# The softmax shift as three bf16 parts instead of one fp32 row

**Profiler page.** One profiled execution on the slowest core, in us unless ns is written; L12 is line 12 of the kernel. 1 busy time (PEld: TensorE's weight loads), 2 busy tenths in 40 slices (PEclk: granted clock), 3 DMA queues, 4 the chain that ended last, 5 costly groups with the idle time before them and its releaser, 6 DMA issues.

```text
span 366.1 us, 11635 instructions
## 1 busy us (share of the span) xinstructions
PE 339.0 (93%) x3795; PEld 290.1 (79%) x3795; DVE 196.9 (54%) x632; ACT 207.6 (57%) x597; POOL 211.6 (58%) x359
## 2 busy tenths in 40 slices
PE   8769999999999999999987896999999999999990
PEld 8555677777776777767766795999999999999980
DVE  2155767787887787877765560144443344443420
ACT  1234777667677667678663201566666666666640
POOL 4875456768689799897536841144444444444431
PEclk9967999999999999999999998799999999999996
DMA  5999300000000000001100292011222112221100
GB/s 141 313 399 418 141 3 2 2 2 3 17 16 31 31 16 31 22 27 42 33 32 31 85 190 73 17 56 56 60 65 65 52 51 65 65 65 57 40 17 0
DMA packets 19161, 25.91 MB, mean 71 GB/s; under 512 B 3234, under 2 KB 14372, under 8 KB 19120
## 3 DMA queue, kind: packets, MB, share of 16 engines
q1 hardware_dynamic: 15760, 18.52, 15.7%
q0 software_dynamic: 2784, 6.32, 5.3%
q10 hardware_dynamic: 576, 0.53, 0.7%
HBM read 17.86 MB, written 7.95 MB: 70 GB/s over the span
## 4 chain that ended last, share of the span: by engine, by line
PE 80%; POOL 5%; issue 3%; DVE 3%; DMA 3%; ACT 2%; SPq 2%; POOLq 0%; ACTq 0%
PE bank L529 19%; PE bank L515 10%; PE bank L305 9%; PE bank L367 8%; PE bank L353 6%; PE bank L538 5%; PE bank L312 3%; PE bank L334 3%; PE bank L405 3%; POOL scratch L981 2%; PE bank L433 2%; PE bank L412 2%; DVE NM L693 2%; PE bank L325 2%; PE bank L406 2%
## 5 line engine op out<-in xcount | busy, mean ns | idle before, releaser
L693 DVE TENSOR_REDUCE NM<-bank 128x4 f32<-128x512 f32 x128 | 84.5, 675 | 26.7 <-PE bank L353 26.6
L568 ACT ACTIVATE Ex<-bank 128x512 f32<-128x512 f32 x128 | 70.5, 612 | 33.5 <-PE bank L312 33.5
L1021 POOL DMA_INDIRECT out<-OUT,G x39 | 38.7, 992 | 75.4 <-DVE OUT L896 73.7
L529 PE MATMUL bank<-H,W2s 128*128 128x128 f32 x624 | 77.6, 278 | 0.0
L529 PEld LDWEIGHTS bank<-H,W2s 128*128 128x128 f32 x624 | 74.4, 195 | 0.0
L880 DVE COPY Ws<-WAll 128x774 f32 x39 | 22.4, 573 | 83.7 <-PE bank L538 82.3
L656 ACT ACTIVATE H<-bank,Ws 128x128 f32<-128x128 f32 x78 | 28.7, 368 | 45.5 <-PE bank L529 45.5
L647 ACT ACTIVATE H<-bank,Ws 128x128 f32<-128x128 f32 x156 | 44.8, 368 | 5.8 <-PE bank L515 3.2
L515 PE MATMUL bank<-GT,Ws 128*128 128x128 f32 x312 | 42.6, 281 | 1.1 <-ACT GT L638 1.1
L515 PEld LDWEIGHTS bank<-GT,Ws 128*128 128x128 f32 x312 | 38.9, 196 | 1.7 <-ACT GT L638 1.7
L305 PE MATMUL bank<-Qm,Kf 32*128 32x512 f32 x256 | 39.1, 665 | 0.9 <-DVE NM L693 0.9
(11 more groups left out here) (103 smaller groups left out, 522.8 us busy)
## 6 DMA issues: line engine op xcount, KB each, us to landing
G<-scratch SPq DMA_DIRECT2D x39, 128.5 KB, 2.1
W2All<-in_w SPq DMA_DIRECT2D x8, 512.0 KB, 9.9
WAll<-in_wa SPq DMA_DIRECT2D x8, 387.0 KB, 9.4
Rows<-in_x SPq DMA_DIRECT2D x7, 256.0 KB, 6.0
ctxs<-in_ctxT SPq DMA_DIRECT2D x7, 256.0 KB, 6.1
scratch<-PadTile SPq DMA_DIRECT2D x5, 128.5 KB, 5.9
out<-OUT,G POOLq DMA_INDIRECT x39, 2.4
scratch<-PadTile ACTq DMA_DIRECT2D x4, 128.5 KB, 5.2
```

What stands on the lines that cost most here:

```text
L529: ins = mm(ps2[h][:, 0:P], W2s[:, u, f * D2 + h * P:f * D2 + (h + 1) * P], H1[:, u, f, :], start=(f == 0), stop=(f == 3))
L568: A(Ex[:, n % 2, t * 512:(t + 1) * 512], psT[t][:, :], ACT.Exp, scale=SCALE).then_inc(S["exp_done"], 1)
L693: V.tensor_reduce(NM[:, n % 2, 32 * t:32 * t + NJ], (psT[0], psT[1], psS[0], psS[1])[t][:, :].rearrange("p (a b) -> p a b", b=P), axis=AX. ...
L1021: G_.indirect_dma_start(out=out, out_offset=bass.IndirectOffsetOnAxis(ap=G[:, c % NG6, 2 * D:ROW].bitcast(I32), axis=0), in_=OUT[:, c % NU ...
```

**Old kernel.**

| | us |
|---|---|
| median of 3 runs | 362.89 (362.59 to 363.89) |
| the profiled execution's time | 367.94 |
| its span | 366.1 |
| TensorE matmul busy | 339.0 (93%) |
| ScalarE busy | 207.6 (57%) |
| VectorE busy | 196.9 (54%) |
| GpSimd busy | 211.6 (58%) |
| between 60 and 180 us: TensorE, VectorE busy of 120 | 118.13, 92.24 |

**Computes.**

```python
def reference(x, ctx, Wq, bq, Wk, bk, Wv, bv, Wo, bo, Wr, br, W1, b1, W2, b2, W3, b3):
    # x, ctx: (32, 128, 128) fp32; 16 heads of 8; 8 experts
    x = x + attention(layernorm(x), ctx, ctx)
    x = x + ffn(layernorm(x))
    return x

# attention
scores = einsum('bhqd,bhkd->bhqk', Q, K) * 8 ** -0.5
attn = softmax(scores, axis=-1)
out = einsum('bhqk,bhkd->bhqd', attn, V)      # then @ Wo.T + bo

# ffn: each token goes to the expert with the largest x @ Wr + br
h = gelu(x @ W1[e] + b1[e]); h = gelu(h @ W2[e] + b2[e]); y = h @ W3[e] + b3[e]
```

**Patch.** The maxima go to a tile of their own, and VectorE splits them in four instructions: round to bf16, subtract, round the rest to bf16, subtract again into bf16. The three parts stand side by side in `NMs`, twelve of each 32 columns. The transpose, the copy to `Sh` and the 16 shift matmuls are in bf16; each selector has ones in three rows instead of one, so that the fp32 accumulation adds the three parts. The transpose now waits for the last step of the split instead of the last maximum.

```diff
--- before.py
+++ after.py
@@ -102,9 +102,11 @@
             Km = sb("Km", [P, 2, NJ, T], where=att)
             Qm = sb("Qm", [P, 2, NJ, T], where=att)
             Vst = sb("Vst", [P, 2, 2, NH * VW], where=att)
-            NM = sb("NM", [P, 2, P], where=att)
-            RowOne = sb("RowOne", [P, NJ, P], where=att)
-            Sh = sb("Sh", [P, 2, P], where=att)
+            NM = sb("NM", [P, 2, NG, NJ], where=att)
+            NMs = sb("NMs", [P, 2, P], BF16, where=att)
+            IdB = sb("IdB", [P, P], BF16, where=att)
+            RowOne = sb("RowOne", [P, NJ, P], BF16, where=att)
+            Sh = sb("Sh", [P, 2, P], BF16, where=att)
             Ex = sb("Ex", [P, 2, NH * P], where=att)
             OTs = sb("OTs", [P, T], where=att)
             On = sb("On", [P, 2, D], where=att)
@@ -141,7 +143,7 @@
                 ln_stats ln_rstd xn_ready bias_added xnT_ps xnT_sb kf_ready q_ps q_ready km_ready qm_ready v_ps v_sb
                 s_ps max_done shT_ps shT_sb st_ps exp_done pv_ps ot_sb d_ps on_ready e_ps oT_sb f_ps x2_ready
                 ln2_stats ln2_rstd x2n_ready x2T_ps x2T_sb lg_ps lg_in onehot_ready rk_ps rk_in pos_ready scattered
-                c_ln c_ln2 c_rec c_lg c_at c_tab c_pow c_pow2 base_ready
+                c_ln c_ln2 c_sp split_done c_rec c_lg c_at c_tab c_pow c_pow2 base_ready
                 tables pad_in passed
                 g_ps g_sb w_ready w2_ready l1_ps h1_ready l2_ps h2_ready l3_ps xb_ready y_ready""".split():
             S[name] = sem(name)
@@ -309,9 +311,8 @@
                     for t in range(NG):
 
                         r = slice(32 * t, 32 * t + 32)
-                        ins = mm(psT[t][:, j * P:(j + 1) * P], RowOne[r, j, :].bitcast(F32R),
-                                 Sh[r, n % 2, :].bitcast(F32R), start=False, stop=(j == NJ - 1),
-                                 tile_position=(32 * t, 0))
+                        ins = mm(psT[t][:, j * P:(j + 1) * P], RowOne[r, j, :], Sh[r, n % 2, :],
+                                 start=False, stop=(j == NJ - 1), tile_position=(32 * t, 0))
                         if j == NJ - 1:
                             ins.then_inc(S["st_ps"], 1)
 
@@ -376,11 +377,11 @@
 
             def shift_t(n):
 
-                W(pe, "max_done", 4 * (n + 1))
+                W(pe, "split_done", n + 1)
                 W(pe, "ot_sb", n - 2)
                 if n < 3:
                     W(pe, "shT_sb", n)
-                nc.tensor.transpose(psX1[:, P:2 * P], NM[:, n % 2, :], ident).then_inc(S["shT_ps"], 1)
+                nc.tensor.transpose(psX1[:, P:P + P // 2].bitcast(BF16), NMs[:, n % 2, :], IdB[:]).then_inc(S["shT_ps"], 1)
 
             def bank_even(i):
 
@@ -559,7 +560,7 @@
 
             def shift_out(n):
                 W(act, "shT_ps", n + 1)
-                nc.scalar.copy(Sh[:, n % 2, :].bitcast(F32R), psX1[:, P:2 * P]).then_inc(S["shT_sb"], 1)
+                nc.scalar.copy(Sh[:, n % 2, :], psX1[:, P:P + P // 2].bitcast(BF16)).then_inc(S["shT_sb"], 1)
 
             def exponentials(n, t):
                 W(act, "st_ps", 4 * n + t + 1)
@@ -610,6 +611,7 @@
                     A(Qf[:, p % 2, :], psA[:, 0:T], ACT.Identity, bias=Bqkv[:, 0:1]).then_inc(S["q_ready"], 1)
 
             act.wait_ge(S["small_in"], 16)
+            nc.scalar.copy(IdB[:], ident)
             nc.scalar.copy(LtOne[:].rearrange("p a b -> p (a b)"), C[:, C_LT:C_LT + 2 * P]).then_inc(S["lt_ready"], 1)
             act.wait_ge(S["wqk_in"], 48)
             act.wait_ge(S["ones_ready"], 2)
@@ -675,7 +677,7 @@
         @block.vector
         def _(dve):
             V = nc.vector
-            done = {name: 0 for name in ("c_ln", "c_ln2", "c_lg", "c_at")}
+            done = {name: 0 for name in ("c_ln", "c_ln2", "c_lg", "c_at", "c_sp")}
 
             def did(name, ins):
 
@@ -688,11 +690,26 @@
 
             def maxima(n, t):
                 W(dve, "s_ps", 4 * n + t + 1)
-                if t == 0:
-                    W(dve, "shT_ps", n - 1)
-                V.tensor_reduce(NM[:, n % 2, 32 * t:32 * t + NJ],
+                V.tensor_reduce(NM[:, n % 2, t, :],
                                 (psT[0], psT[1], psS[0], psS[1])[t][:, :].rearrange("p (a b) -> p a b", b=P),
                                 axis=AX.X, op=ALU.max, negate=True).then_inc(S["max_done"], 1)
+
+            def split(n, step):
+
+                part = lambda k: NMs[:, n % 2, :].rearrange("p (t c) -> p t c", c=32)[:, :, k * NJ:(k + 1) * NJ]
+                if step == 0:
+                    W(dve, "max_done", 4 * (n + 1))
+                    W(dve, "shT_ps", n - 1)
+                    did("c_sp", V.tensor_copy(part(0), NM[:, n % 2]))
+                elif step == 1:
+                    again("c_sp")
+                    did("c_sp", V.tensor_tensor(NM[:, n % 2], NM[:, n % 2], part(0), op=ALU.subtract))
+                elif step == 2:
+                    again("c_sp")
+                    did("c_sp", V.tensor_copy(part(1), NM[:, n % 2]))
+                else:
+                    again("c_sp")
+                    V.tensor_tensor(part(2), NM[:, n % 2], part(1), op=ALU.subtract).then_inc(S["split_done"], 1)
 
             def norm_sums(i):
                 for m in first_norm(i):
@@ -832,11 +849,18 @@
                 norm_means(i)
                 if seq(i + 2):
                     maxima(i + 2, 3)
+                    split(i + 2, 0)
                 if rc is not None:
                     choice(rc, 4)
+                if seq(i + 2):
+                    split(i + 2, 1)
                 if pair_if(i, 5) is not None:
                     norm2_factors(pair_if(i, 5))
+                if seq(i + 2):
+                    split(i + 2, 2)
                 norm_factors(i)
+                if seq(i + 2):
+                    split(i + 2, 3)
 
             V.memset(Idle[:], 0.0).then_inc(S["idle_set"], 1)
             dve.wait_ge(S["small_in"], 16)
@@ -910,7 +934,7 @@
             G_ = nc.gpsimd
             half = C[:, C_HALF:C_HALF + 4]
 
-            G_.memset(NM[:], 0.0)
+            G_.memset(NMs[:], 0.0)
             G_.memset(Vst[:], 0.0).then_inc(S["ones_ready"], 1)
             pool.wait_ge(S["ones_ready"], 1)
             G_.memset(Vst[:].rearrange("p a b (h w) -> p (a b h) w", w=VW)[:, :, DH:DH + 1], 1.0).then_inc(S["ones_ready"], 1)
@@ -920,7 +944,7 @@
             G_.memset(PadTile[:, 2 * D:ROW].bitcast(I32), TOKENS).then_inc(S["const_zero"], 1)
             pool.wait_ge(S["small_in"], 16)
             for j in range(NJ):
-                G_.tensor_scalar(RowOne[:, j, :].bitcast(F32R), C[:, C_ONE:C_ONE + P], C[:, C_JROW + j:C_JROW + j + 1], 0.0,
+                G_.tensor_scalar(RowOne[:, j, :], C[:, C_ONE:C_ONE + P], C[:, C_JROW + j:C_JROW + j + 1], 0.0,
                                  op0=ALU.mult, op1=ALU.add)
             pool.wait_ge(S["tok_in"], 16)
             G_.tensor_copy(Rows[:, :, 2 * D].bitcast(I32), Tok[:]).then_inc(S["ones_ready"], 1)
@@ -1061,7 +1085,7 @@
     cst[:, C_ROUND:C_ROUND + NE] = REGION * np.arange(NE) - (P - 1)
     cst[:, C_ROW:C_ROW + NT] = P * np.arange(NT)
     cst[:, C_HALF:C_HALF + 4] = -0.5
-    cst[:, C_JROW:C_JROW + NJ] = (p[:, None] & 31) == np.arange(NJ)
+    cst[:, C_JROW:C_JROW + NJ] = ((p[:, None] & 3) == np.arange(NJ)) & ((p[:, None] & 31) < 3 * NJ)
     arrays = {
         "x": a["x"].transpose(1, 0, 2),
         "ctxT": a["ctx_1024"].transpose(2, 0, 1).reshape(D, TOKENS),
```

**Estimate beforehand.** The prediction took TensorE to bound the kernel where the change acts: 0.25 x 32 = 8 us saved, most lost in a wait on VectorE, about 1 us kept. It forecast 361.8 us, range 357.0 to 368.0.

**After the run.** Change in run time: +3.4%.

The changed kernel took 377.70 us, median of 6 runs (374.50 to 379.26), against 364.38 us for the kernel before (362.59 to 365.60, 6 runs): a ratio of 1.0337, 95% interval 1.0297 to 1.0377. By this ratio, an estimate from all the runs, the kernel is 12.3 us slower; the two medians alone differ by 13.3 us.

What follows compares the result with a forecast made beforehand.

Steps and rivals of the forecast that it cites:

- TensorE's saving: Attention stage: bf16 shift matmuls save 0.2 us a slot and the transpose half of 0.11 us; 8 us over 32 slots.
- The price of the split: Four dependent VectorE instructions a slot, 0.20 to 0.23 us apart, finish some 0.9 us after the last maximum.
- a loop of 5.78 us: Attention slot: split 0.95, transpose to first maximum 1.51, maxima with what stands between 3.32 us; last maxima already 5.78 apart.
- The wait of the transpose: With TensorE 0.2 us early, the transpose and all behind it wait for VectorE; most of the 8 us goes there.
- The other side: Dependent split steps take 0.3 us each, the loop is 0.2 us a slot longer, 369 us; slower by over 0.5%: 0.30.

**Why the prediction was wrong.**

The forecast was 361.8 us, between 357 and 368, most of TensorE's saving lost in a wait and about 1 us kept; the kernel took 377.7 us. In what follows, the split is the four new VectorE instructions of a sequence (its steps), and a slot is the time from one shift transpose to the next.

**The main cause.** Four dependent VectorE instructions now stand between the last maximum of a sequence and everything that TensorE needs next. With the split alone added to the kernel before, and nobody reading it, the kernel took 375.6 us against 363.0, a loss as large as the changed kernel's. Over half of the changed kernel's loss is GpSimd's work on SBUF beside it. A step took 0.17 us when GpSimd was quiet and 0.36 to 0.47 us in most cases beside its mask writes, so that ten of the 32 splits took 1.48 to 2.72 us instead of 0.84, and the ten slots that end with them hold 7.7 of the 9.4 us that the attention stage grew by. With three of the four key masks taken away the changed kernel's loss fell from 3.4% to 1.4%, while the same edit left the kernel before at 0.9979 of its time.

The stretch is the part that the forecast lacked, but it is not the whole cost of the split. Against the kernel with the bf16 path and no split (ratio 0.9825) the changed kernel lost some 19 us, and with one mask it still lost some 11 us. Part of that is the wait that the forecast had in its sum.

**TensorE's saving: right in mechanism, a little large.** Forecast were 8 us; with the bf16 path and no split the kernel gained 6.4 us (ratio 0.9825; 5.2 us by the medians). The shift matmuls added 0.22 us instead of 0.40 to the chain, the transpose 0.06 instead of 0.11: 0.23 x 32 = 7.4 us.

**The price of the split: the step that failed.** The forecast put the split at some 0.9 us in every slot (0.95 us of a loop of 5.78 us). Its source, "Dependent ones of that size follow each other at 0.20 to 0.23 us", was read after the attention stage, where GpSimd ran only an instruction that issues an indirect DMA, and applied to a place where GpSimd writes masks and normalised rows. Ten splits took 1.48 to 2.72 us instead. The trace of before had the warning. These are its timelines of GpSimd and of VectorE in another slot: the same kind of instruction, on two small tiles in SBUF, that takes 0.19 us in the quiet place takes 0.37 us while GpSimd scales rows of the normalisation.

```profile
167.06 0.87 POOL L975 TENSOR_SCALAR Rows<-Rows,nmean,rstd 128x128 f32<-128x128 f32 x2
```

```profile
167.60 0.37 DVE L752 TENSOR_TENSOR pick<-logit,best 128x32 f32<-128x32 f32 x1
```

And the timelines of GpSimd and of VectorE around 94 us show four key masks running across the end of the last maximum (93.69 + 0.66 = 94.35 us), just where the split was to be put:

```profile
93.87 1.85 POOL L954 TENSOR_SCALAR Km<-Kf,C 128x256 fp32r<-128x256 f32 x4 [2.04 <-ACT Kf L606]
```

The Trainium skill, page "SBUF — State Buffer", section "SBUF: two separate sides", says that VectorE and GpSimd share one pair of ports, which an instruction of either takes for itself until it ends, and that on VectorE's side this concerns instructions with two SBUF inputs or in a two-port mode. This case's trace agrees for the masks: in the split stretched at 120 us the steps start at 120.56, 121.00 and 121.46 us, one for each mask instruction of some 0.46 us (1.85 / 4), while the maxima, which read PSUM, took 0.68 us on average beside GpSimd's compute and 0.67 us without it. It does not agree for every GpSimd instruction. Ten last steps of a split began 0.01 to 0.03 us into GpSimd's power operation on 128x2 elements, which lasts 0.72 us, and took 0.19 to 0.20 us; here the measurement decides.

**The wait of the transpose: right in short splits.** The forecast named TensorE's transpose as the place where the saving is lost, with a slot about as long as before. Where the split stays short that is what came: the 17 slots that end with a split under 0.9 us took 86.1 us with the bf16 path and no split, 88.7 us before, and 89.8 us in the changed kernel. The transpose is also where TensorE stands in the changed kernel (14.1 us of matmul waits).

**A second way round the loop: left out.** The quotients (the attention output divided by its softmax sum) stand behind the split in VectorE's order, and the next scores wait for them. With the wait of the transpose absent and present, the fp32 kernel with a split took 375.6 and 374.9 us. The idle time of VectorE that was to hold the split is there behind short splits (one of at most 0.85 us cost next to nothing where nobody read it) and not behind the stretched ones. With the transpose moved behind other TensorE work the changed kernel still took 370.4 us.

**The other side.** The forecast put the way to a slower kernel at 0.3 us a step in all slots and 369 us. The direction was right, the form wrong: the steps took 0.25 us on average (32.1 / 128), and not all slots lost a little, but ten of 32 a lot. In the kernel with the unread split the chain of waits runs through VectorE in a stretched slot and through TensorE in the next one, so the time lost in the first is not made up in the second.

**A term that was not in the sum.** Some stops of TensorE were followed by a lower clock. In the changed kernel one cast took 1.42 us, TensorE stood 1.99 us (144.25 to 146.24), and windows of its trace show what followed. The columns are the window and its length in us, the busy time of TensorE, its weight loads, VectorE, ScalarE and GpSimd, the granted TensorE clock, and the share and rate of DMA:

```profile
144.00:146.00 2.00, 0.25 (x3) 0.01 (x1) 1.90 (x4) 0.64 (x2) 2.00 (x5) 1.00 0.18 64
146.00:148.00 2.00, 1.76 (x8) 0.84 (x8) 0.83 (x4) 1.18 (x4) 1.76 (x3) 0.55 0.04 8
148.00:150.00 2.00, 2.00 (x38) 1.60 (x34) 1.85 (x5) 0.66 (x3) 0.08 (x1) 0.60 0.19 66
```

At a granted clock of 0.55 and 0.60 these 4 us are worth 2 x (0.45 + 0.40) = 1.7 us, an estimate. In the run with the unread split two such places are worth 5.1 us by the same estimate. That the stop brought the low clock on was not tested by itself; the kernel with one mask, whose transposes waited less (6.3 us of matmul waits), had a clock of 1.00 from 60 to 190 us.

**What stays open.** How the loss left with one mask (ratio 1.0140) divides between the 0.84 us of an unstretched split, the remaining stretch (4.1 us over 0.17 us a step in its trace) and the transpose's wait was not tried apart. Nor was the split in bf16 form without a wait, so the transpose's own share in the changed kernel is only bracketed, by the 5 us that moving it gave back together with shorter splits. And one mask was not tried with the unread split, so that its loss comes from the stretch is read from its trace alone: the six slots behind its long splits hold 9.4 of the 11.3 us that its attention stage grew by.

**What to carry to other kernels.**

Price a small VectorE instruction from rows at the place where it will run, with GpSimd's timeline beside it: here the same step took 0.17 us alone and 0.42 us beside a mask write. Before putting work on an engine between a result and its readers, follow its program order to all that stands behind it, not only to the instruction that waits for the new semaphore: where slots are bound by different engines, as with the unread split, idle time on average is no room (VectorE was busy 92.24 of 120 us before, and four short instructions a slot cost over 12 us). A saving on the busiest engine (6.4 us here) can be worth less than the chain of four dependent instructions on the next one that pays for it (some 19 us here).

**What the hardware showed that was not expected.**

- A cast of 128x16 elements took 1.42 us, against 0.17 us alone. It began at 143.46 us, 0.01 us before GpSimd's four masks (1.82 us together), and ended after about three of them.
- Not every GpSimd instruction stretched the steps beside it. Fourteen steps of the changed kernel that ran wholly or partly beside the instruction that issues an indirect DMA took 0.16 to 0.20 us. With the unread split one cast of 0.79 us at 169.03 us began beside such an instruction and ended under a mask.
- The stop that was followed by half clock was 1.99 us long in the changed kernel. Between 84 and 108 us, where TensorE waited up to 0.9 us at a time and was busy 22.4 of 24 us, the granted clock stayed at 1.00. With the unread split the clock fell to 0.58 from 100 us, though the stop before it was of 0.61 us.
